# Expert 0's weights in two halves, and three moved steps of the attention, in an eight-core macaron block

## The chip, the cores and the metric

The kernel runs on all eight cores of one Trainium2 chip, one sequence of 512 tokens on each, with no exchange between cores. The metric is device time in microseconds (us) of the slowest core: the median of three runs of the kernel before is 146.63 us (146.49 to 146.76).

## The reference

Each core computes a feed-forward part (FFN), an attention part, and the feed-forward part again, each added to the running rows `x` of 512 tokens by 128 features. Cut to what matters:

```python
x = x + 0.5 * ffn(layernorm(x))
x = x + attn(layernorm(x))
x = x + 0.5 * ffn(layernorm(x))

def ffn(x):
    probs = softmax(x @ gate_w.T + gate_b)          # 8 experts, the best 2 per token
    h = relu(einsum('nd,edh->neh', x, w1) + b1)     # 128 -> 512
    y = einsum('neh,eho->neo', h, w2) + b2          # 512 -> 128
    return einsum('ne,neo->no', dense_gate, y)

def attn(x):
    q, k, v = rms_norm(x) projected to 8 heads of 16
    q, k = [1, t, t (x) t / sqrt 2] of q and k      # second order Taylor features
    return (q @ (k.T v)) / max(q @ sum(k), eps) @ w_out
```

## The kernel before, in words

All eight experts are computed for all tokens, and the gate of those not chosen is zero. The products have 32-bit precision from reduced passes: every operand is split into a high part, rounded by ScalarE, and a low part, which VectorE (or GpSimd) makes by subtraction, and a product is three matmuls, high by high, high by low, low by high (`three`, and `mm1`).

The tokens are two halves of 256 (g = 0, 1). Their rows are normalised, transposed on TensorE (`transpose_xn`), rounded (`round_xT`) and split (`split_xT`). `LN1`, `LN_ATTN` and `LN2` name the three normalisations, +1 that of half 1. A feed-forward part (`ffn`, with FFN1 and FFN2) is a loop over units u: `mm1(u)` makes one bank of hidden values, ScalarE rounds it (`round_h`), VectorE splits it (`split_h`), and `mm2` of the unit three back (LAG) multiplies it by the second weights. Each engine has its own loop, and the tables `PROJECT_UNIT`, `HI_UNIT` and `POOL_LO` and the lines `if u == ...` in `misc`, `after_split`, `before_split` and the ScalarE loop say what else is done in which unit. So the order on every engine is written out by hand, and semaphores tie the engines together.

The first weights of each expert lack one feature, the last, whose row is subtracted from all others by a matmul with the matrix `less_last` (`project_weights`, line 914). For experts 0 and 1 the bias is added there, by four small matmuls with `b1_col` (line 920). For experts 2 to 7 the bias is transposed (`transpose_bias`), split into `b1r` (lines 599 and 1459), and the DMA queue of SyncE (SP) writes it into the last row of the weights (`place_bias`, line 416). SP's own order is: the tokens and small tensors, the weights of part numbers 2, 1 and 3 (part 2e is expert e's first weights, 2e+1 its second; part 0 is loaded from ScalarE's queue), the bias's high part, which waits for `b1_hi`, its low part, which waits for `b1_lo`, and then parts 4 to 9, the attention's weights and parts 10 to 15:

```python
load_part(3)
place_bias(0)
place_bias(1)
for e in (2, 3, 4):
    load_part(2 * e)
    load_part(2 * e + 1)
```

In the opening, TensorE runs eight filler matmuls, the projection of expert 0 (512 columns into the bank Q), the bias transpose into DEN, the bias of expert 0, a filler, the transposes of half 0, three fillers and unit 0. Behind unit 0 follow the transposes of half 1, unit 1, expert 1's projection, unit 2 and expert 2's projection, which waits for part 4.

Between FFN1 and FFN2 lies the attention. Keys and values of a 128-token chunk are copied by ScalarE (`copy_kv`), their second-order products made by GpSimd (`key_pairs`, line 552) and VectorE (`key_features`, lines 1320 to 1323), summed over tokens (`sum_keys`), transposed and placed (`place_kvA`, `place_kvB`). Query forms (`query_forms`) are matmuls whose squares ScalarE makes. `heads_den` gives the denominators, whose reciprocals VectorE makes (`invert_den`), `heads_out` the numerators, `divide` their quotient and `project` the product with the output weights, which `add_attention` (line 1311) adds to x. For half 0 this happens between the parts, for half 1 in the first units of FFN2. The residual sum of FFN1 is `add_ffn` (line 1304), and `transpose_raw` (line 871) transposes x of half 1 right behind it. The banks of TensorE's results are few: DEN serves as hidden bank, as bank of the bias transpose and of denominators, Q as projection, keys and row bank, and in FFN2's first eight units the hidden values have two banks only.

## Time and profile before

| | us |
|---|---|
| median of 3 runs | 146.63 |
| the profiled execution, its own time | 146.29 |
| its span on the slowest core (core 0) | 144.2 |
| spans of the eight cores | 143.4 to 144.2 |
| TensorE busy on core 0 | 137.7 (95%) |
| VectorE | 100.6 (70%) |
| ScalarE | 69.9 (49%) |
| GpSimd | 47.8 (33%) |

The profiled execution is 0.34 us under the median of the runs. Its own time is 2.1 us more than the span, which runs from the first to the last instruction. The mean granted clock of TensorE is 1.000 on every core. A busy TensorE is not one at its peak, since matmuls are pipelined and their ends are modelled; a row marked x2 holds two passes of one matmul. PE is TensorE, PEld its weight load, DVE VectorE, ACT ScalarE, POOL GpSimd, SPq the DMA queue of SyncE.

### The profile page before, as it was taken

Reading aid. Unit: us, or ns where it says so; the run is one execution under the profiler, and the core shown is the slowest. Engines: PE = TensorE matmul, PEld = TensorE weight load, DVE = VectorE, ACT = ScalarE, POOL = GpSimd, SP = SyncE. Lnnn points to the kernel's source line nnn. Section 1 sums busy time; section 2 is a strip of 40 time slices with the busy share of each in tenths; the row PEclk is TensorE's granted clock in tenths of the full one; section 3 lists DMA queues with packets and bytes.
Section 4 is the critical chain, followed back from the end, with each engine's and each line's share of the span. In section 5 each row is a group of like instructions: output and inputs, shape, how many; then the busy total and the mean of one; then the engine's idle time right before and its main releaser. Section 6 shows DMA issues by size and latency. Waiting matters only on the chain.

```text
span 144.2 us, 2865 instructions; the slowest of 8 cores (143.4 to 144.2 us)
## 1 busy us (share of the span) xinstructions
PE 137.7 (95%) x1038; PEld 117.5 (81%) x1038; DVE 100.6 (70%) x256; ACT 69.9 (49%) x141; POOL 47.8 (33%) x73
## 2 busy tenths in 40 slices
PE   6999999999999999998899999999799999999992
PEld 6687977777789999987778678689799998788991
DVE  2649996575876866976794655997599747557482
ACT  3146648776764654353665164163434544343410
POOL 7507223346296394349340010001222014032130
DMA  3569897282010251230000000005000056300102
GB/s 110 108 180 232 211 293 198 29 170 60 0 41 9 36 62 41 41 36 0 0 5 0 0 5 2 5 2 57 16 5 0 5 88 106 102 15 22 36 0 73
DMA packets 10119, 8.65 MB, mean 60 GB/s; under 512 B 1458, under 2 KB 8306, under 8 KB 10106
## 3 DMA queue, kind: packets, MB, share of 16 engines
q1 hardware_dynamic: 9962, 8.22, 25.9%
q10 hardware_dynamic: 144, 0.26, 0.5%
q8 instruction: 8, 0.13, 0.4%
q14 instruction: 5, 0.04, 0.1%
HBM read 8.16 MB, written 0.29 MB: 59 GB/s over the span
## 4 chain that ended last, share of the span: by engine, by line
PE 72%; issue 16%; DVE 5%; POOL 4%; ACT 1%; POOLq 0%; DVEq 0%
PE z L796 6%; PE y L776 5%; PE y L777 5%; PE y L775 5%; PE z L801 5%; PE z L797 5%; PE N L775 3%; PE Q L914 3%; PE N L776 3%; PE N L777 3%; PE y L1101 3%; PE DEN L801 2%; PE DEN L796 2%; PE DEN L797 2%; PE N L991 2%
## 5 line engine op out<-in xcount | busy, mean ns | idle before, releaser
L594 ACT ACTIVATE hh<-z 128x512 fp32r<-128x512 f32 x46 | 27.6, 599 | 34.3 <-PE z L801 34.0
L1152 DVE SCALAR_TENSOR_TENSOR hl<-z,hh 128x512 fp32r<-128x512 f32 x46 | 31.5, 687 | 16.9 <-ACT hh L594 16.3
L524 POOL TENSOR_TENSOR acc<-acc,gy 128x256 f32<-128x256 f32 (+1 forms) x18 | 16.6, 924 | 40.0 <-DVE gy L1176 40.0
L775 PE MATMUL y<-hh,w2h 128*128 128x256 f32 (+1 forms) x72 | 24.2, 336 | 0.0
L796 PE MATMUL z<-xTh,w1h 128*128 128x256 f32 (+1 forms) x76 | 22.4, 313 | 0.3 <-DVE w1l L1299 0.3
L776 PE MATMUL y<-hl,w2h 128*128 128x256 f32 (+1 forms) x72 | 21.9, 304 | 0.0
L777 PE MATMUL y<-hh,w2l 128*128 128x256 f32 (+1 forms) x72 | 21.9, 304 | 0.0
L797 PE MATMUL z<-xTh,w1l 128*128 128x256 f32 (+1 forms) x76 | 21.6, 303 | 0.0
L801 PE MATMUL z<-xTl,w1h 128*128 128x256 f32 (+1 forms) x76 | 18.1, 303 | 0.0
L1152 DVE SCALAR_TENSOR_TENSOR hl<-DEN,hh 128x512 fp32r<-128x512 f32 x18 | 12.4, 690 | 7.8 <-ACT hh L594 7.6
L594 ACT ACTIVATE hh<-DEN 128x512 fp32r<-128x512 f32 x18 | 10.8, 600 | 11.0 <-PE DEN L801 10.8
L516 POOL TENSOR_TENSOR w2l<-stage,w2h 128x512 fp32r<-128x512 f32 x8 | 10.3, 1295 | 16.7 <-ACT w2h L646 16.7
L796 PEld LDWEIGHTS z<-xTh,w1h 128*128 128x128 f32 x76 | 14.3, 188 | 1.9 <-issue 0.6
L470 POOL TENSOR_TENSOR rstd<-var,mhalf 128x2 f32<-128x2 f32 x6 | 4.2, 700 | 33.1 <-DVE var L1206 27.1
L775 PEld LDWEIGHTS y<-hh,w2h 128*128 128x128 f32 x72 | 13.5, 188 | 1.9 <-issue 0.7
L776 PEld LDWEIGHTS y<-hl,w2h 128*128 128x128 f32 x72 | 13.6, 189 | 1.7 <-issue 1.2
L797 PEld LDWEIGHTS z<-xTh,w1l 128*128 128x128 f32 x76 | 14.3, 188 | 0.7
L777 PEld LDWEIGHTS y<-hh,w2l 128*128 128x128 f32 x72 | 13.6, 188 | 0.7
L801 PEld LDWEIGHTS z<-xTl,w1h 128*128 128x128 f32 x76 | 12.1, 188 | 0.7
L775 PE MATMUL N<-hh,w2h 128*128 128x256 f32 (+1 forms) x32 | 10.8, 339 | 0.0
L776 PE MATMUL N<-hl,w2h 128*128 128x256 f32 (+1 forms) x32 | 9.8, 308 | 0.0
L777 PE MATMUL N<-hh,w2l 128*128 128x256 f32 (+1 forms) x32 | 9.8, 307 | 0.0
(233 smaller groups left out, 283.2 us busy)
## 6 DMA issues: line engine op xcount, KB each, us to landing
stage<-in_w SPq DMA_DIRECT2D x15, 256.0 KB, 6.7
gate<-gates_dr SPq DMA_DIRECT2D x14, 128.0 KB, 4.5
gate<-gates_dr SPq DMA_DIRECT2D x6, 256.0 KB, 5.5
stage<-in_w ACTq DMA_DIRECT2D x1, 256.0 KB, 3.4
x<-in_x SPq DMA_DIRECT2D x2, 128.0 KB, 3.0
out<-x SPq DMA_DIRECT2D x2, 128.0 KB, 1.7
phq<-in_wkv SPq DMA_DIRECT2D x1, 128.0 KB, 6.6
phq<-in_wq SPq DMA_DIRECT2D x1, 64.0 KB, 6.1
```

What stands on the lines that cost most here:

```text
L516: pool.tensor_tensor(part_lo[n][rows], stage[rows, n, :], part_hi[n][rows].bitcast(F32), ALU.subtract).then_inc(w_lo[n], 1)
L524: pool.tensor_tensor(acc[:, tokens(q)], acc[:, tokens(q)], gy[:, q % 2, 0:width(q)], ALU.add).then_inc(acc_done, 1)
L594: act.activation(hh[:, v % RING, :], z_of(v), ACT.Relu).then_inc(h_hi, 1)
L775: pe.matmul(out, a_hi, b_hi, start=start, stop=False)
L776: pe.matmul(out, a_hi, b_lo, start=False, stop=False)
L777: return pe.matmul(out, a_lo, b_hi, start=False, stop=stop)
L796: pe.matmul(out[:, cc * w:(cc + 1) * w], w1h[:, e, col], x_hi, start=(cc == 0), stop=False)
L797: pe.matmul(out[:, cc * w:(cc + 1) * w], w1l[:, e, col], x_hi, start=False, stop=False)
L801: mm = pe.matmul(out[:, cc * w:(cc + 1) * w], w1h[:, e, col], x_lo, start=False, stop=(cc == len(cols) - 1))
L914: mm = pe.matmul(projected(e), less_last[:, :], stage[:, 2 * e, :], start=True, stop=(e >= COLUMN_EXPERTS))
L1101: pe.matmul(y[:, 0, 0:P], filler[:, :], filler[:, :], start=True, stop=True)
L1152: dve.scalar_tensor_tensor(hl[:, v % RING, :], z_of(v), 0.0, hh[:, v % RING, :].bitcast(F32), ALU.max, ALU.subtract).then_inc(h_lo, 1)
```

## The change

1. Expert 0's first weights are made in two column halves of 256, the first in bank Q, the second in the second y bank (`project_first`, `round_first`, `split_first`). Unit 0 needs the first half only, unit 1 both. The second half comes behind the transposes of half 0. The bias transpose stands behind it, its rounding behind ScalarE's two weight roundings, and its split in `after_split` of unit 0. The transposes of half 1 move from unit 0 to unit 1. Two fillers go.
2. `key_features(0, 0)` moves from FFN1's last units to behind `add_ffn`, the statistics and the raw split.
3. `heads_den(0)` moves ahead of `query_forms(1, 0)`.
4. `project(1)` moves ahead of unit 5 of FFN2, `add_attention(1)` and its statistics from unit 5 to 4, the normalisation from unit 6 to 5, GpSimd's step with it.

```diff
@@ -368,6 +368,12 @@
         def sum_of(i):
             return Q_tok if i == 2 * NH - 1 else M_tok
+        def first_columns(a):
+            return slice(a * CU * P, (a + 1) * CU * P)
+
+        def first_bank(a):
+            return (Q_bank, y[:, 1, :])[a][:, 0:CU * P]
+
         def source_of(n):
             return projected(parts[n][1]) if parts[n][0] == 1 else stage[:, n, :]
@@ -565,14 +571,14 @@
                             attention_lo(LO_UNITS.index(u))
                         if u == 29:
                             inverse_deviation(LN_ATTN)
-                    elif u == 6:
+                    elif u == 5:
                         inverse_deviation(LN2 + 1)
                     for q in range(len(ORDER)):
                         if ffn_of(q) == f and gate_unit(q) == u:
                             add_gated(q)
                     if f == FFN1 and u == 27:
                         for n in range(PARTS):
-                            pool.wait_ge(w_lo[n], 1)
+                            pool.wait_ge(w_lo[n], 2 if n == 0 else 1)
                         pool.memset(phk[:, :, :, FA + FB_ONE + 1:FF], 0.0).then_inc(attn_cst, 1)
                         pool.memset(numA, 0.0).then_inc(attn_cst, 1)
                         pool.memset(denA, 0.0).then_inc(attn_cst, 1)
@@ -644,6 +650,10 @@
                 else:
                     act.wait_ge(w_loaded[n], 16)
                 act.activation(part_hi[n][rows], source_of(n)[rows, :], ACT.Copy).then_inc(w_hi[n], 1)
+
+            def round_first(a):
+                act.wait_ge(w_projected[0], a + 1)
+                act.activation(w1h[:, 0, first_columns(a)], first_bank(a), ACT.Copy).then_inc(w_hi[0], 1)
             def scale_weights(step):
@@ -714,7 +724,7 @@
                         if ffn_of(q) == f and PAIR_UNITS[i] == u:
                             copy_rows(i)
                     if f == FFN1:
-                        if u == 0:
+                        if u == 1:
                             round_xT(LN1 + 1)
                         if u == 3:
                             exps(0)
@@ -745,9 +755,10 @@
             act.dma_start(stage[:, 0, :], w1_d[0, :, :]).then_inc(w_loaded[0], 16)
             first_bias()
+            round_first(0)
+            round_xT(LN1)
+            round_first(1)
             round_bias()
-            round_part(0)
-            round_xT(LN1)
             ffn(FFN1)
             square(0, 0)
             act.wait_ge(raw_full, 1)
@@ -784,8 +795,12 @@
                     pe.wait_ge(w_lo[2 * e], 1)
                     if e == COLUMN_EXPERTS:
                         pe.wait_ge(b1_placed, 32)
+                if v == 2:
+                    pe.wait_ge(b1_lo, 1)
                 need(pe, h_lo, last_in(Z_BANK, v) + 1)
                 opens = q in OPENING and k == 0
+                if v == 1:
+                    pe.wait_ge(w_lo[0], 2)
                 if opens:
                     pe.wait_ge(xT_hi, (LN1, LN2)[f] + g + 1)
@@ -896,10 +911,22 @@
                     mm = pe.transpose(M[0:QUAD + E, (c - c0) * P:(c - c0 + 1) * P], gates_hl[:, c, :].bitcast(F32), ident[:, :])
                 mm.then_inc(gT_full, 1)
+            def project_first(a):
+
+                if a == 0:
+                    pe.wait_ge(less_last_ready, 1)
+                    pe.wait_ge(w_loaded[0], 16)
+                    pe.wait_ge(b1_col_ready, 1)
+                pe.matmul(first_bank(a), less_last[:, :], stage[:, 0, first_columns(a)], start=True, stop=False)
+                for k in range(CU):
+                    mm = pe.matmul(first_bank(a)[:, k * P:(k + 1) * P], b1_col[:, 0, a * CU + k, :], ident[:, :],
+                                   start=False, stop=(k == CU - 1))
+                mm.then_inc(w_projected[0], 1)
+
             def project_weights(e):
-                if e == 0:
-                    pe.wait_ge(less_last_ready, 1)
+                if e == 1:
+                    pe.wait_ge(w_lo[0], 2)
                 elif e == 2:
                     pe.wait_ge(xT_lo, LN1 + 2)
                 elif e == 3:
@@ -912,9 +939,6 @@
                     pe.wait_ge(w_lo[2 * (e - 2)], 1)
                 pe.wait_ge(w_loaded[2 * e], 16)
                 mm = pe.matmul(projected(e), less_last[:, :], stage[:, 2 * e, :], start=True, stop=(e >= COLUMN_EXPERTS))
-                if e == 0:
-                    transpose_bias()
-                    pe.wait_ge(b1_col_ready, 1)
                 if e < COLUMN_EXPERTS:
                     for k in range(KC):
                         mm = pe.matmul(projected(e)[:, k * P:(k + 1) * P], b1_col[:, e, k, :], ident[:, :],
@@ -1047,6 +1071,9 @@
                     if f == FFN2 and u == 1:
                         pe.wait_ge(q_squared, QCH)
+                    if f == FFN2 and u == 5:
+                        pe.wait_ge(gT_plain, 2)
+                        project(1)
                     if u < UNITS:
                         mm1(f * UNITS + u)
                     misc(f, u)
@@ -1062,7 +1089,7 @@
                     if ffn_of(q) == f and PAIR_UNITS[i] == u:
                         gate_rows(i)
                 if f == FFN1:
-                    if u == 0:
+                    if u == 1:
                         transpose_xn(LN1 + 1)
                     if u == 2:
                         logits(0)
@@ -1085,9 +1112,6 @@
                         heads_out(1)
                     if u == 3:
                         transpose_gates(1)
-                    if u == 5:
-                        pe.wait_ge(gT_plain, 2)
-                        project(1)
                     if u == 7:
                         transpose_xn(LN2 + 1)
                     if u == 8:
@@ -1103,10 +1127,12 @@
             pe.wait_ge(filler_ready, 1)
             keep_busy(8)
             pe.wait_ge(ident_ready, 1)
-            project_weights(0)
+            project_first(0)
             keep_busy(1)
             transpose_xn(LN1)
-            keep_busy(3)
+            project_first(1)
+            transpose_bias()
+            keep_busy(1)
             ffn(FFN1)
             transpose_acc(1)
             transpose_last(1)
@@ -1125,8 +1151,8 @@
             transpose_xn(LN_ATTN + 1)
             query_forms(0, 4)
             transpose_kv()
+            heads_den(0)
             query_forms(1, 0)
-            heads_den(0)
             heads_out(0)
             query_forms(1, 1)
             pe.wait_ge(wo_loaded, 16)
@@ -1298,6 +1324,11 @@
                 dve.wait_ge(w_hi[n], 1)
                 dve.tensor_tensor(part_lo[n][rows], source_of(n)[rows, :], part_hi[n][rows].bitcast(F32),
                                   ALU.subtract).then_inc(w_lo[n], 1)
+
+            def split_first(a):
+                dve.wait_ge(w_hi[0], a + 1)
+                dve.tensor_tensor(w1l[:, 0, first_columns(a)], first_bank(a), w1h[:, 0, first_columns(a)].bitcast(F32),
+                                  ALU.subtract).then_inc(w_lo[0], 1)
             def add_ffn(r, g):
                 dve.wait_ge(res_full, r + 1)
@@ -1402,6 +1433,10 @@
             def after_split(f, u):
                 if f == FFN1:
                     if u == 0:
+                        dve.wait_ge(b1_hi, 1)
+                        dve.tensor_tensor(b1r[:, 1, :], DEN[0:E * KC, 0:P], b1r[:, 0, :].bitcast(F32),
+                                          ALU.subtract).then_inc(b1_lo, 1)
+                    if u == 1:
                         split_xT(LN1 + 1)
                         router_weights()
                     if u == 7:
@@ -1425,15 +1460,13 @@
                         statistics(LN_ATTN)
                     if u == 29:
                         normed(LN_ATTN)
-                    if u == 35:
-                        key_features(0, 0)
                 else:
                     if u in (1, 2):
                         invert_den(HC + u - 1)
-                    if u == 5:
+                    if u == 4:
                         add_attention(1)
                         statistics(LN2 + 1)
-                    if u == 6:
+                    if u == 5:
                         normed(LN2 + 1)
                     if u == 7:
                         split_xT(LN2 + 1)
@@ -1455,16 +1488,16 @@
             dve.wait_ge(x_loaded[1], 16)
             statistics(LN1 + 1)
             normed(LN1)
-            dve.wait_ge(b1_hi, 1)
-            dve.tensor_tensor(b1r[:, 1, :], DEN[0:E * KC, 0:P], b1r[:, 0, :].bitcast(F32), ALU.subtract).then_inc(b1_lo, 1)
-            split_part(0)
+            split_first(0)
             split_xT(LN1)
             normed(LN1 + 1)
+            split_first(1)
             ffn(FFN1)
             add_ffn(RES1 + 1, 1)
             statistics(LN_ATTN + 1)
             dve.wait_ge(raw_hi, 1)
             dve.tensor_tensor(xTl[:, half(1)], M[:, 0:TH], xTh[:, half(1)].bitcast(F32), ALU.subtract).then_inc(raw_lo, 1)
+            key_features(0, 0)
             key_features(0, 1)
             for c in range(HC):
                 key_features(1, c)
```

How the instructions stand, at three places. In all lists of the changed kernel the line numbers are its own: 1299 became 1330, 1235 became 1261, 1215 became 1241, 1152 became 1178, 1459 became 1437. First VectorE in the opening; `w1l` is the low part of expert 0's first weights, `b1r` the split bias, `hl` the low part of a unit's hidden values. Before:

```order
L1459 TENSOR_TENSOR b1r<-DEN,b1r 32x128 [waits b1_hi]
L1299 TENSOR_TENSOR w1l<-Q,w1h 128x512 [waits w_hi0]
L1235 TENSOR_TENSOR xTl<-M,xTh 128x256 [waits xT_hi]
L1215 TENSOR_SCALAR xn<-x,mv,rstd 128x127 [waits rstd_ready]
L1215 TENSOR_SCALAR xn<-x,mv,rstd 128x127
L1152 SCALAR_TENSOR_TENSOR hl<-z,hh 128x512 [waits h_hi]
```

In the changed kernel:

```order
L1330 TENSOR_TENSOR w1l<-Q,w1h 128x256 [waits w_hi0]
L1261 TENSOR_TENSOR xTl<-M,xTh 128x256 [waits xT_hi]
L1241 TENSOR_SCALAR xn<-x,mv,rstd 128x127 [waits rstd_ready]
L1241 TENSOR_SCALAR xn<-x,mv,rstd 128x127
L1330 TENSOR_TENSOR w1l<-y,w1h 128x256 [waits w_hi0]
L1178 SCALAR_TENSOR_TENSOR hl<-z,hh 128x512 [waits h_hi]
L1437 TENSOR_TENSOR b1r<-DEN,b1r 32x128 [waits b1_hi]
```

The bias split has moved from ahead of the weights' split to behind the first unit's split. SP's queue in the same stretch stands as before, here of the changed kernel (`stage` is the landing place of the weights, the last two rows are parts 4 and 5):

```order
L414 DMA stage<-in_w 128x512
L416 DMA stage<-in_w 128x4x128 x2
L422 DMA w1h<-b1r 1x24x128 [waits b1_hi]
L422 DMA w1l<-b1r 1x24x128 [waits b1_lo]
L414 DMA stage<-in_w 128x512
L416 DMA stage<-in_w 128x4x128
```

So the loads of parts 4 and up follow a wait for b1_lo in both kernels, and what moved is the step that sets it.

Second, VectorE at the end of FFN1 (`stage<-kv` are the key features, `x<-M,x` the residual sum). Before:

```order
L1176 SCALAR_TENSOR_TENSOR gy<-y,b2c,gate 128x256 [waits acc_done,row_loaded0,y_part]
L1322 TENSOR_TENSOR stage<-kv 128x8x8 [waits kv_copied]
L1323 SCALAR_TENSOR_TENSOR stage<-kv 128x8x16
L1304 SCALAR_TENSOR_TENSOR x<-M,x 128x256 [waits res_full]
L1190 BN_STATS stats<-x 128x6 [waits res_ready]
```

In the changed kernel:

```order
L1202 SCALAR_TENSOR_TENSOR gy<-y,b2c,gate 128x256 [waits acc_done,row_loaded0,y_part]
L1335 SCALAR_TENSOR_TENSOR x<-M,x 128x256 [waits res_full]
L1216 BN_STATS stats<-x 128x6 [waits res_ready]
L1216 BN_STATS stats<-x 128x6
L1218 MEMSET idle 128x1 [waits ln_step]
L1221 BN_AGGR mv<-stats 128x2 x2
L1227 TENSOR_SCALAR flat<-mv 128x2 [waits ln_step]
L1229 SCALAR_TENSOR_TENSOR var<-mv,flat 128x2 [waits flat_ready]
L1499 TENSOR_TENSOR xTl<-M,xTh 128x256 [waits raw_hi]
L1353 TENSOR_TENSOR stage<-kv 128x8x8 [waits kv_copied]
```

The two rows of key features that stood ahead of the sum now stand behind the statistics and the raw split.

Third, VectorE in units 4 to 6 of FFN2 (`x<-M,x` is the sum of the attention of half 1, `xn` the normalised rows, `acc` and `gy` gate products). Before:

```order
L1176 SCALAR_TENSOR_TENSOR acc<-y,b2c,row_pair 128x256 [waits res_full,row_ready,y_part]
L1152 SCALAR_TENSOR_TENSOR hl<-z,hh 128x512 [waits h_hi]
L1311 TENSOR_TENSOR x<-M,x 128x256 [waits res_full]
L1190 BN_STATS stats<-x 128x6 [waits res_ready]
L1190 BN_STATS stats<-x 128x6
L1192 MEMSET idle 128x1 [waits ln_step]
L1195 BN_AGGR mv<-stats 128x2 x2
L1206 TENSOR_SCALAR var<-mv 128x2 [waits ln_step]
L1152 SCALAR_TENSOR_TENSOR hl<-z,hh 128x512 [waits h_hi]
L1215 TENSOR_SCALAR xn<-x,mv,rstd 128x127 [waits rstd_ready]
L1215 TENSOR_SCALAR xn<-x,mv,rstd 128x127
L1176 SCALAR_TENSOR_TENSOR gy<-y,b2c,row_pair 128x256 [waits acc_done,res_full,row_ready,y_part]
```

In the changed kernel:

```order
L1342 TENSOR_TENSOR x<-M,x 128x256 [waits res_full]
L1216 BN_STATS stats<-x 128x6 [waits res_ready]
L1216 BN_STATS stats<-x 128x6
L1218 MEMSET idle 128x1 [waits ln_step]
L1221 BN_AGGR mv<-stats 128x2 x2
L1232 TENSOR_SCALAR var<-mv 128x2 [waits ln_step]
L1202 SCALAR_TENSOR_TENSOR acc<-y,b2c,row_pair 128x256 [waits res_full,row_ready,y_part]
L1178 SCALAR_TENSOR_TENSOR hl<-z,hh 128x512 [waits h_hi]
L1241 TENSOR_SCALAR xn<-x,mv,rstd 128x127 [waits rstd_ready]
L1241 TENSOR_SCALAR xn<-x,mv,rstd 128x127
L1178 SCALAR_TENSOR_TENSOR hl<-z,hh 128x512 [waits h_hi]
L1202 SCALAR_TENSOR_TENSOR gy<-y,b2c,row_pair 128x256 [waits acc_done,res_full,row_ready,y_part]
```

The sum and statistics now stand ahead of the gate product of the first block and unit 5's split, and unit 6's split ahead of the second gate product.

## Rows read from the trace of the kernel before

**Rows 1.** page, section 2: TensorE's busy tenths in 40 slices of the span
```profile
PE   6999999999999999998899999999799999999992
```

**Rows 2.** spans and mean granted clock of the cores, core 7
```profile
core 7: 143.5 us, clock 1.000
```

**Rows 3.** chain of waits, core 0, 0 to 20 us: start, us, what
```profile
4.91 1.71 PE Q L914 x2
...
10.20 0.31 PE N L864 x2
...
12.06 0.89 PE y L920 x8
...
13.66 0.86 PE N L914 x2
```

**Rows 4.** timeline, core 0, opening: start, us, engine, line, operation [idle before]
```profile
7.16 0.28 DVE L1459 TENSOR_TENSOR b1r<-DEN,b1r 32x128 fp32r<-32x128 f32 x1 [0.77 <-ACT b1r L599]
...
8.04 0.74 SPq L416 DMA_DIRECT2D w1l<-b1r  x1
...
8.82 0.51 SPq L408 DMA_DIRECT2D stage<-in_w  x1
...
9.23 0.39 PE L796 MATMUL z<-xTh,w1h 128*128 128x256 f32 x1 [0.30 <-DVE w1l L1299]
...
10.23 0.60 ACT L594 ACTIVATE hh<-z 128x512 fp32r<-128x512 f32 x1 [1.50 <-PE z L801]
...
10.87 0.69 DVE L1152 SCALAR_TENSOR_TENSOR hl<-z,hh 128x512 fp32r<-128x512 f32 x1 [0.85 <-ACT hh L594]
```

**Rows 5.** issue to landing of expert 2's first weights: core 0, then core 1
```profile
DMA to landing us min/median/max: 3.8/3.8/3.8
...
DMA to landing us min/median/max: 3.0/3.0/3.0
```

**Rows 6.** timeline, core 7, expert 2's projection
```profile
12.79 1.10 PE L914 MATMUL N<-stage,less_last 128*128 128x512 f32 x2
```

**Rows 7.** timeline, core 0, end of the first feed-forward part
```profile
64.71 3.66 POOL L552 TENSOR_TENSOR stage<-kv 128x896 f32<-128x896 f32 x2
...
66.07 0.48 DVE L1176 SCALAR_TENSOR_TENSOR gy<-y,b2c,gate 128x256 f32<-128x256 f32 x1 [2.14 <-PE y L777]
...
66.60 1.91 DVE L1323 SCALAR_TENSOR_TENSOR stage<-kv 128x128 f32<-128x128 f32 x1
...
68.43 0.41 DVE L1304 SCALAR_TENSOR_TENSOR x<-M,x 128x256 f32<-128x256 f32 x1
...
68.90 0.44 PE L871 MATMUL M<-ident,x 128*128 128x128 f32 x2 [0.87 <-DVE x L1304]
...
69.37 0.39 ACT L754 ACTIVATE xTh<-M 128x256 fp32r<-128x256 f32 x1 [0.71 <-PE M L871]
...
69.97 0.42 DVE L1467 TENSOR_TENSOR xTl<-M,xTh 128x256 fp32r<-128x256 f32 x1
```

**Rows 8.** timeline, core 0, around the denominators of half 0
```profile
77.02 0.45 ACT L703 ACTIVATE stage<-DEN 128x128 f32<-128x128 f32 x2 [0.60 <-PE DEN L999]
...
77.11 0.38 PE L775 MATMUL z<-nTh,wu_h 128*128 128x256 f32 x1
...
77.35 0.69 ACT L694 ACTIVATE phq<-z,bias 128x512 f32<-128x512 f32 x1
```

**Rows 9.** timeline, core 0, second feed-forward part
```profile
96.05 0.41 DVE L1347 TENSOR_TENSOR stage<-N,stage 128x256 f32<-128x256 f32 x1
...
97.51 0.60 PE L1042 MATMUL M<-wo,stage 128*128 128x128 f32 x4
...
98.95 0.41 DVE L1311 TENSOR_TENSOR x<-M,x 128x256 f32<-128x256 f32 x1
...
101.84 0.44 PE L864 MATMUL M<-ident,xn 128*128 128x128 f32 x2 [0.90 <-DVE xn L1215]
...
102.73 0.42 DVE L1235 TENSOR_TENSOR xTl<-M,xTh 128x256 fp32r<-128x256 f32 x1
```

## The prediction

> **What bounds the kernel now.** I began with the page. TensorE is busy for 90% or more of every slice from 3.6 to 65 us [rows 1], so what the change is worth is read from TensorE's idle time and from whatever new idle time it gets, and a delay of TensorE before 14 us reaches the end whole. The spans come next: core 7 ends 0.7 us below core 0's 144.2 [rows 2]. I take core 0, the slowest, and check against core 7, whose opening runs earlier. Then the waits, read where they stand in the timeline: TensorE waits 0.30 us for the low half of expert 0's weights before the first unit [rows 4], 0.87 for VectorE's residual sum at the end of the first feed-forward part [rows 7], and 0.90 for VectorE's normalised rows in the second [rows 9]. The change touches all three.
>
> **Part 1, expert 0 in two halves.** The opening is a chain. The projection of 512 columns starts at 4.91 and takes 1.71 for what later takes 0.86 [rows 3], so this core's first passes run at half the later rate. Then come the bias passes, the rounding on ScalarE, VectorE's split, and unit 0 at 9.23 [rows 4]. With halves: 4.91, plus half of 1.71, plus two of four bias passes (half of 0.89, doubled for the slow stretch: 0.89), gives 6.65. A filler (0.22), the two token transposes (0.31), the second half's projection (0.43) and bias (0.45), the bias transpose and a filler (0.33, at 0.11 a pass) give 8.4. By then the first halves are rounded and split. Unit 0 starts **0.8 us earlier**, at 8.4.
>
> Where does it go? In front of unit 2 the token transposes of half 1 used to stand after unit 0; now they stand behind expert 1's projection, so their rounding is exposed. Unit 0 takes 0.7 when it is not interrupted (9.1), unit 1 waits for the second low half and takes 0.97 with the wait, as unit 0 did with its wait (10.1), expert 1's projection takes 0.86 + 0.89 (11.8). The rounding ends 0.47 + 0.38 after the transposes begin (as 68.90, 69.37 and 0.39 in [rows 7] show), at 12.7, and unit 2 with its wait ends at 13.7. Before, it ended at 13.66, where expert 2's projection starts [rows 3]. The gain of the first unit is gone before the third is done.
>
> Then the queue. SP issues, in this order, the bias row's high part (waits b1_hi), its low part (waits b1_lo), and only then the weights of experts 2 to 4. Before, b1_lo was there by 7.44 (7.16 and 0.28) and SP, still busy with the high part, was not held by it: the loads follow at 8.82 [rows 4]. Now b1_lo stands on VectorE behind the split of unit 0. That split starts 0.64 after ScalarE's rounding of the unit (10.23 to 10.87), which starts at 9.1: 9.74, its successor 0.64 later, 0.28 for the bias, so b1_lo comes at 10.66 instead of 7.44. One issue of 0.78 (8.04 to 8.82) follows: expert 2's load is issued at **11.5 instead of 8.8**. It landed 3.8 us after its issue on core 0, where earlier loads were still in flight, and 3.0 on core 1 [rows 5]. With a queue that is now empty ahead of it I take 3.4, between the two: 14.9. TensorE is there at 13.7 and stands until then. Cost on core 0 against 13.66: 0.05 for the semaphore and +1.25; with 3.0 it is +0.85, with 3.8 +1.65. Core 7 started this projection at 12.79 [rows 6]. The first halves wait for the bias column, which no core has much before 5 us, so its new opening is hardly ahead of core 0's and its load, too, comes at about 14.9: +2.1 on a span of 143.5, so 145.6, just above core 0's 144.2 + 1.25. For the slowest core I book **+1.4** (0.9 to 2.2). The later loads move too, by some 2.6 us, but they are not waited for anywhere in the rows; expert 3's projection comes five microseconds after expert 2's.
>
> **Part 2, key features of half 0.** VectorE's L1323 takes 1.91 us because GpSimd's pair products run until 68.37; the residual sum starts behind it at 68.43 and TensorE's transposes at 68.90 after 0.87 idle [rows 7]. Without the two steps in front, the sum follows the gate product (ends 66.55) and its four transposes (0.5), at 67.1, and TensorE goes straight on at 68.03. The next link is ScalarE: its square of the query forms comes first (0.6, to 68.66), then it rounds the raw rows by 69.05 instead of 69.76, and VectorE, no longer busy with statistics then, splits them by 69.5 instead of 70.39. TensorE's key products wait for these two, the first for 69.05 behind a query form that ends at 69.03, the third for 69.5. So it gets back its idle time, −0.85. The moved steps cost VectorE some 0.5 and fit in before the keys of half 1 are copied. What could eat it is GpSimd: the statistics now run while its product still does. The row nearest to them, L1176 at 66.07, is not stretched (0.48, as alone), L1323 is. The Trainium skill (SBUF — State Buffer, Who interferes with whom) says that a VectorE instruction with at most one SBUF input, outside the 2-port modes, does not contend with GpSimd, and one with two SBUF inputs does; L1323 agrees, and by it the statistics run free and the sum keeps −0.85. If they were blocked like L1323, they would start at 68.4 and the split would end at 70.0: −0.4. I book **−0.85**, by L1176, bounds −0.9 and −0.4.
>
> **Part 3, denominators first.** TensorE had transposed the sums and had a query form (from 77.11) to do while ScalarE placed them (77.02 to 77.47) [rows 8]. Now the denominators are next and wait until 77.50: 0.4 idle. Their second part needs the square that ends at 78.04 (77.35 and 0.69), about when TensorE reaches it. Nothing downstream was waiting for the reciprocals: the output matmuls end after them. So **+0.4** (0 if it is hidden, 0.6 with a reload of weights after the wait).
>
> **Part 4, half 1's projection.** It moves before unit 5's six passes (0.7), from 97.51 to 96.8 [rows 9]; its input is ready by 96.46 (96.05 and 0.41). The residual sum then starts about 0.65 after the projection, at 97.5 instead of 98.95. Behind the statistics stand now the gate product and unit 5's split, so the normalised rows come at 100.4 instead of 101.8, and TensorE, there at 100.8, no longer stands 0.90. Late next is the low half of the tokens: VectorE has unit 7's split first (until 102.24), so it ends at 102.66 instead of 103.15, and unit 8 ends at 102.95 instead of 103.62. **−0.65** (−0.9 if the whole wait goes, −0.4 if it is only the shift of the low half).
>
> **Sum.** +1.4 − 0.85 + 0.4 − 0.65 = +0.3. With the loads of eight cores the slowest landing counts, not the middle one, which adds some 0.1: +0.4. The profiled execution took 146.29, the median of the runs is 146.63, 0.34 more. 146.63 + 0.4 = **147.0**. By the ends: 0.9 − 0.9 + 0 − 0.9 = −0.9, and 2.2 − 0.4 + 0.6 − 0.4 = +2.0. About 0.2%, 0.3 us, is what a measurement of this kernel can tell from no change.
>
> **Rivals.** *Fast landing, faster than before.* The load of expert 2 decides: with it 3.0 after issue or less on every core, part 1 costs under 0.9 and the moved steps win: 0.9 − 0.85 + 0.4 − 0.65 = −0.2, with 2.6 us −0.6: 146.0 to 146.4. For it: nothing else is in flight then, and core 1 shows 3.0. Against: core 0 shows 3.8, core 7's start of 12.79 leaves it the least slack, and the slowest of eight landings counts. Chance 0.25. *Statistics blocked.* Part 2 gives 0.4 only, +0.85 in all: 147.5. L1176 speaks against. Chance 0.08. *The clock falls in the new pause.* The mean granted clock is 1.00, the 2.4 GHz level, on core 7 [rows 2] as on the others, in spite of two waits of 0.9, but the new one is 1.2 to 2.2. The opening's passes took double until 6.62 (4.91 and 1.71) [rows 3]; if as much work again, some 5 us, ran at half rate, it would cost 2.7 us: 149.7. The Trainium skill (TensorE: Matmul & The Clock Gate, The HAM clock gate) has TensorE throttled again after idling, a rule against this change. No row shows a fall. Chance 0.05. *The change doesn't do what it says*: if unit 0's 0.8 us survived because the projection does not wait for its load, the sum is −1.9, 144.7; the order lists forbid it, 0.02. The forecast keeps 0.60, its own range 146.5 to 147.9.
>
> **Numbers.** Faster: 0.20 of the fast landing and 0.02: 0.22. Slower: 0.45 of the forecast, 0.08 and 0.05: 0.58. Within 0.2%: the rest of the forecast, 0.15, and 0.05 of the fast landing: 0.20. The range runs from the fast landing to the forecast with a late landing on one core, 146.1 to 148.1; clock and full gain are left out.
>
> **What would show it.** Unit 0 at about 8.4; SP's load of expert 2 at 11.5; a wait of TensorE for a load near 14; no wait at the raw transposes; a new one of 0.4 at the denominators, on ScalarE; none at the token transposes near 101. It is wrong if expert 2's projection starts before 14.3, if the raw transposes still wait, or if the granted clock falls.

## The result and the profile after

The changed kernel takes 150.28 us (median of 4 runs) against 146.56 (4 runs beside them): 1.0254 of the time before, 95% interval 1.023 to 1.0278. That is 3.7 us slower; the forecast was 147.0, the range 146.1 to 148.1.

I read the cores first. Span and mean granted clock of each core, changed kernel:

```profile
core 0: 144.2 us, clock 1.000
core 1: 144.6 us, clock 1.000
core 2: 144.7 us, clock 0.999
core 3: 147.4 us, clock 0.977
core 4: 147.7 us, clock 0.977
core 5: 145.5 us, clock 0.988
core 6: 146.1 us, clock 0.988
core 7: 146.2 us, clock 0.988
```

The cores at 1.00 are near the kernel before, where the eight cores took 143.4 to 144.2 us. The others come in two steps, 0.988 and 0.977, and are up to 3.5 us longer. Which cores they are changes from one execution to the next. In the profiled execution and three more (150.12 to 150.43 us), 19 of 32 cores stood at one of these two values, and at least one core at 0.977 each time. The time is that of the slowest core, so each of these executions paid the larger step. Here and below, counts and ratios leave out the few executions in which all cores of one die read a lower clock together, of the changed kernel one of 164.96 us. One more execution took 154.44 us and is not among the 32 cores either: it had three cores at 0.977 and one at 0.955, whose span was 152.7 us.

Where the clock falls shows in the page's slices (core 4, 40 slices of 3.7 us), beside [rows 1]:

```profile
PE   6895999999999999999998999999999999999992
...
PEclk9999559999999999999999999999999999999999
```

and finer in the stretches of the same core (busy time and count of each engine, then the granted clock as a fraction of 2.4 GHz, then the DMA's share and rate):

```profile
12.00:14.00 2.00, 0.93 (x6) 0.76 (x6) 0.96 (x4) 1.38 (x3) 1.28 (x6) 1.00 0.55 172
14.00:16.00 2.00, 1.29 (x3) 0.78 (x3) 1.29 (x2) 0.09 (x1) 0.00 (x0) 0.69 1.05 113
16.00:18.00 2.00, 2.00 (x9) 1.52 (x8) 0.00 (x0) 0.60 (x1) 0.00 (x0) 0.50 0.93 274
18.00:20.00 2.00, 2.00 (x10) 2.00 (x11) 1.37 (x7) 0.29 (x1) 0.00 (x0) 0.50 0.97 245
20.00:22.00 2.00, 2.00 (x10) 1.76 (x10) 1.59 (x5) 0.95 (x3) 0.97 (x1) 0.60 0.81 230
22.00:24.00 2.00, 2.00 (x13) 1.48 (x11) 1.90 (x9) 1.17 (x2) 0.32 (x1) 1.00 0.90 270
```

From 16 to 20 us TensorE runs at the lower of its two levels, 1.2 GHz, and the stretches of 0.69 and 0.60 on either side hold some of both levels. What is missing from full speed there is 2.00 x (0.31 + 0.50 + 0.50 + 0.40) = 3.4 us, which is this core's 3.5 us over core 0. The cores at 0.988 lose half of it (core 5: 2.00 x (0.44 + 0.41) = 1.7 us). In front of the fall stands the new wait for expert 2's weights. Timeline of core 4, start and duration, in brackets the idle time and what ended it:

```profile
14.71 1.98 PE L941 MATMUL N<-stage,less_last 128*128 128x512 f32 x2 [1.25 <-DMA stage<-in_w]
```

How that wait arises shows on core 0, whose clock stayed up (timeline, several engines; SPq is SP's queue):

```profile
8.02 0.37 PE L811 MATMUL z<-xTh,w1h 128*128 128x256 f32 x1
...
10.24 0.27 DVE L1437 TENSOR_TENSOR b1r<-DEN,b1r 32x128 fp32r<-32x128 f32 x1
...
10.54 0.74 SPq L422 DMA_DIRECT2D w1l<-b1r  x1
...
11.32 0.51 SPq L414 DMA_DIRECT2D stage<-in_w  x1
...
12.37 0.36 PE L811 MATMUL DEN<-xTh,w1h 128*128 128x256 f32 x1 [0.56 <-ACT xTh L618]
...
14.43 1.10 PE L941 MATMUL N<-stage,less_last 128*128 128x512 f32 x2 [1.13 <-DMA stage<-in_w]
```

Unit 0 starts 1.2 us earlier than in [rows 4], but core 0 had the latest opening of the eight there (unit 0 at 8.24 to 9.23 us); over all cores the median start went from 8.55 to 8.16, 0.4 us. VectorE makes the low half of the bias at 10.24 instead of 7.16, SP issues expert 2's load at 11.32 instead of 8.82, and TensorE stands 1.13 us. Before, there was no wait in this place on core 0. Over the eight cores the new wait is 0.99 to 1.52 us.

The three moves, core 0, to be laid beside [rows 7], [rows 8] and [rows 9]:

```profile
65.70 3.60 POOL L558 TENSOR_TENSOR stage<-kv 128x896 f32<-128x896 f32 x2
...
68.37 0.42 DVE L1335 SCALAR_TENSOR_TENSOR x<-M,x 128x256 f32<-128x256 f32 x1 [0.81 <-PE M L861]
...
68.83 0.49 DVE L1216 BATCH_NORM_STATS2 stats<-x 128x6 f32<-128x128 f32 x2
68.87 0.42 PE L886 MATMUL M<-ident,x 128*128 128x128 f32 x2
...
69.57 0.38 ACT L765 ACTIVATE xTh<-M 128x256 fp32r<-128x256 f32 x1
...
69.97 0.43 DVE L1499 TENSOR_TENSOR xTl<-M,xTh 128x256 fp32r<-128x256 f32 x1
...
77.04 0.45 ACT L713 ACTIVATE stage<-DEN 128x128 f32<-128x128 f32 x2 [0.60 <-PE DEN L1023]
...
77.63 0.64 PE L1038 MATMUL DEN<-phq,stage 128*32 128x128 f32 x16 [0.43 <-ACT stage L713]
...
97.99 0.42 DVE L1342 TENSOR_TENSOR x<-M,x 128x256 f32<-128x256 f32 x1 [0.39 <-PE M L1066]
...
101.33 0.38 PE L879 MATMUL M<-ident,xn 128*128 128x128 f32 x2
```

This core is 0.93 us late since the opening (expert 2's projection at 14.43 instead of 13.50), so a start at the old time means a gain. The raw rows' transposes (68.87) no longer wait, and VectorE now waits for TensorE, not TensorE for VectorE. The statistics take 0.49 us while GpSimd's product runs on until 69.30, as long as in the kernel before, where they began at 68.88 behind its end. The denominators have the new wait, 0.43 us on ScalarE's placed sums. The token transposes near 101 have lost their bracket of 0.90.

### The profile page after: what moved, and what is told of

It is laid out like the page before. It is cut to its first block, busy times and chain, and to the rows that moved or that the text cites. A ratio compares the mean times of both kernels' runs of the same rounds, so it can differ in the third digit from the quotient of the medians.

```text
span 147.7 us, 2866 instructions; the slowest of 8 cores (144.2 to 147.7 us)
## 1 busy us (share of the span) xinstructions
PE 140.1 (95%) x1036; PEld 119.9 (81%) x1036; DVE 98.8 (67%) x257; ACT 69.8 (47%) x142; POOL 47.7 (32%) x73
## 3 DMA queue, kind: packets, MB, share of 16 engines
HBM read 8.16 MB, written 0.29 MB: 57 GB/s over the span
## 4 chain that ended last, share of the span: by engine, by line
PE 78%; issue 6%; DMA 4%; DVE 4%; POOL 4%; ACT 1%; SPq 0%; POOLq 0%; DVEq 0%; ACTq 0%
PE z L811 7%; PE z L816 6%; PE z L812 6%; PE y L786 6%; PE y L788 6%; PE y L787 6%; PE N L786 3%; PE N L787 3%; PE N L788 3%; DMA x<-in_x 2%; PE DEN L816 2%; PE DEN L811 2%; PE DEN L812 2%; DMA stage<-in_w 2%; PE Q L941 2%
## 5 line engine op out<-in xcount | busy, mean ns | idle before, releaser
L811 PE MATMUL z<-xTh,w1h 128*128 128x256 f32 (+1 forms) x76 | 23.1, 321 | 0.1
L812 PE MATMUL z<-xTh,w1l 128*128 128x256 f32 (+1 forms) x76 | 22.1, 309 | 0.0
```

The source lines that it names most:

```text
L811: pe.matmul(out[:, cc * w:(cc + 1) * w], w1h[:, e, col], x_hi, start=(cc == 0), stop=False)
L812: pe.matmul(out[:, cc * w:(cc + 1) * w], w1l[:, e, col], x_hi, start=False, stop=False)
```

## The experiments

Each run stands as a ratio to the kernel before, timed beside it (medians 146.39 to 146.48), with its 95% interval. For a core I say "fallen" where its mean granted clock is 0.989 or less.

### Is it the late load, and is it the idle time?

**Loads first.** The changed kernel with SP's queue in another order:

```diff
-            place_bias(0)
-            place_bias(1)
             for e in (2, 3, 4):
                 load_part(2 * e)
                 load_part(2 * e + 1)
+            place_bias(0)
+            place_bias(1)
```

> The changed kernel, with one edit on SP: the weights of experts 2 to 4 are issued ahead of the two bias rows, whose low half is what came late. Theory Q (the late load opens the pause before expert 2's projection, and the clock falls in that pause): the load is issued by 6 instead of 11.3 us, the pause of 1.1 us before that projection is gone, every core's clock reads 0.998 or more, and the time is 145.3 to 146.3 us, that is 0.991 to 0.998 of the kernel before. Theory H (the clock falls because of the new opening itself, halves and transposes in another order, whatever is loaded): the pause is gone but some cores still read 0.988 or 0.977 and the time stays at 148 us or more (1.010 and up).

Measured 145.10 us, 0.9913 (0.990 to 0.9926), a little under the expected time. No core has fallen in any execution. Core 0 (timeline):

```profile
12.29 0.36 PE L811 MATMUL DEN<-xTh,w1h 128*128 128x256 f32 x1 [0.56 <-ACT xTh L618]
...
13.05 1.02 PE L941 MATMUL N<-stage,less_last 128*128 128x512 f32 x2
```

The new opening and its wait of 0.56 us are still there; only the wait for the load is gone. So the order of SP's queue alone turns 2.5% slower into 0.9% faster, and theory H falls.

**The wait filled.** The late load stays, and TensorE works while it waits. In `project_weights`:

```diff
                 elif e == 2:
+                    keep_busy(9)
                     pe.wait_ge(xT_lo, LN1 + 2)
```

> The changed kernel, with nine filler matmuls (0.11 us each, 1.0 us together) put on TensorE right in front of its wait for expert 2's weights. They take the place of idle time, the load is as late as in the changed kernel. Theory Q with the clock: expert 2's projection starts as late as in the changed kernel (14.3 to 14.8 us), but no core's clock falls, so the time is 146.5 to 147.5 us (1.000 to 1.007 of the kernel before), against 1.025 for the change. Rival (the late load costs by itself, or other waits make the clock fall, such as the 0.56 us for ScalarE's rounding two units earlier): cores at 0.988 and 0.977 remain and the time is 149 us or more.

Measured 147.06 us, 1.0059 (1.0034 to 1.0085); one core of 64 has fallen. Each filler is two passes, so nine take 2.0 us and not the 1.0 that I expected: expert 2's projection starts at 15.71 on core 0, 1.3 us later than in the changed kernel, and still the whole is 3.2 us faster than it. With five of them:

> The changed kernel with five filler matmuls in front of TensorE's wait for expert 2's weights. In the run with nine, each took 0.22 us (two passes of 0.11), 2.0 us together, and they outlasted the load; five take 1.1 us and end about when it lands. Theory Q (idle time of TensorE in that place makes the clock fall): expert 2's projection starts at 14.4 to 14.9 us, as in the changed kernel, no core's clock falls in most runs, and the time is 146.0 to 146.6 us (0.997 to 1.001 of the kernel before). Rival (a stall's rest of some tenths is enough): cores at 0.988 and 0.977 remain and the time is 148.5 us or more.

Measured 147.1 us, 1.0046 (1.002 to 1.0073): above what I expected, but none of 88 cores has fallen. What is left of the wait is 0.17 us on core 0, 0.43 at most and nothing on four cores. The expected time was read from core 0's span of 144; the slowest core of an execution had 144.8 to 146.4. These two runs separate the two costs. The late load by itself is still in them: 147.1 is 2.0 us more than with the loads first (145.1), 1.45 of it the later start of expert 2's projection on core 0 (14.50 against 13.05); the rest was not traced. With it, the whole change would cost +0.7 us. The other 3.2 us (150.28 less 147.1) come only where TensorE is idle in that wait.

**The late bias split alone**, in the kernel before. Unit 2 writes the bank that the split reads, so it waits for the split; the profile shows no idle time of TensorE there:

```diff
+                if v == 2:
+                    pe.wait_ge(b1_lo, 1)
...
-            dve.wait_ge(b1_hi, 1)
-            dve.tensor_tensor(b1r[:, 1, :], ...).then_inc(b1_lo, 1)
             split_part(0)
...
             def after_split(f, u):
                 if f == FFN1:
                     if u == 0:
+                        dve.wait_ge(b1_hi, 1)
+                        dve.tensor_tensor(b1r[:, 1, :], ...).then_inc(b1_lo, 1)
                         split_xT(LN1 + 1)
```

> The kernel before with one thing of the change alone: VectorE makes the low half of the bias rows behind the split of unit 0 instead of before it; expert 0 is made whole and nothing else moves. Theory Q: SP, which waits for it ahead of expert 2's weights, issues them at about 11.3 instead of 8.8 us, TensorE stands about 1 us before expert 2's projection, and on some cores the clock falls behind it: 148.5 to 150.5 us (1.013 to 1.027), most of the change's loss without its halves or moves. Theory H: the pause costs its own length alone, clocks stay at 1.00, and the time is 147.3 to 148 us (1.005 to 1.009).

Measured 152.34 us, 1.0394 (1.0374 to 1.0413), more than either theory gave. I had put SP's issue at 11.3 us as in the changed kernel; without halves unit 0 and its split are later, and SP issues at 12.66. The wait is 1.74 to 2.61 us in the profiled execution, and in the five executions together 35 of 40 cores have fallen, nearly all to 0.977. On core 5:

```profile
15.89 1.59 PE L916 MATMUL N<-stage,less_last 128*128 128x512 f32 x2 [2.61 <-DMA stage<-in_w]
```

So one moved VectorE instruction of 0.27 us makes more than the whole loss without halves or other moves. The sum comes out near it: 146.4 + 2.6 (the longest wait) + 3.4 (the clock's larger step) = 152.4.

### The moves, together and one by one

All three moves in the kernel before, without the halves:

> The kernel before with the three moves of the change alone (key features of half 0, denominators, half 1's projection), expert 0 made whole as before. By the prediction's terms: -0.85 + 0.4 - 0.65 = -1.1 us, 145.5 us, 0.9925 of the kernel before, all clocks at 1.00. If the key features' move gains nothing because the statistics stand behind GpSimd, -0.6 us or less (0.996). If the loss of the change came from the moves, 1.01 or more.

Measured 145.58 us, 0.9939 (0.9926 to 0.9952), -0.9 us. Then each alone. The key features:

```diff
-                    if u == 35:
-                        key_features(0, 0)
...
+            key_features(0, 0)
             key_features(0, 1)
```

> The kernel before with only the key features of half 0 moved behind the low half of the raw rows. Prediction's term: -0.85 us (0.9942 of the kernel before; bounds -0.9 to -0.4), TensorE's idle time of 0.87 us before the raw rows' transposes gone. Rival (the statistics stand behind GpSimd's product, or another engine gives the time back later): -0.4 us or less (0.997).

Measured 0.9946 (0.9931 to 0.9961), -0.8 us: the term holds. The denominators:

```diff
+            heads_den(0)
             query_forms(1, 0)
-            heads_den(0)
```

> The kernel before with only the denominators of half 0 put ahead of the first query form of half 1. Prediction's term: +0.4 us (1.0027), as a new wait of 0.4 us of TensorE for ScalarE's placed sums. Rival (the reciprocals come earlier and let the output matmuls and half 0's chain start earlier, so the wait is paid back): within 0.15 us of the kernel before or faster (0.999 to 1.001).

Measured 1.0051 (1.0036 to 1.0066), +0.7 us. The sign is right, the term too small. From the transposes of the sums (PE L999) to the second part of the output products (PE L1020) core 0 needs 4.86 us (76.21 to 81.07) instead of 4.34 (76.54 to 80.88), 0.52 more, of which 0.43 is the wait. Nothing gives it back: half 1's projection starts at 97.68 instead of 97.51, on a core whose transposes were 0.33 earlier, so 0.5 late. Half 1's projection, moved with its sum, statistics and normalisation (the diff shows TensorE's new lines):

```diff
             for u in range(UNITS + LAG):
+                    if f == FFN2 and u == 5:
+                        pe.wait_ge(gT_plain, 2)
+                        project(1)
                     if u < UNITS:
                         mm1(f * UNITS + u)
```

> The kernel before with only half 1's projection moved ahead of unit 5 of the second feed-forward part, and the residual sum, statistics and normalisation one unit earlier with it. Prediction's term: -0.65 us (0.9956; bounds -0.9 to -0.4), the wait of 0.90 us at the token transposes near 101 us gone. Rival (the moved steps delay the gate product and the split in front of them, and TensorE waits for these instead): -0.2 us or less (0.9986 and up).

Measured 0.9967 (0.9957 to 0.9978), -0.5 us, inside the bounds. The three alone add up to -0.6 and together gave -0.9, which the intervals allow. This run also holds an accident that is worth more than its number. In the profiled execution (149.92 us, which is not in the ratio) core 7 had the kernel before's opening, and expert 2's weights, issued at 7.53 us, took 6.7 us to land there, against 3.8 and 3.0 in [rows 5]. Its timeline row, then the stretches behind it:

```profile
14.39 2.05 PE L914 MATMUL N<-stage,less_last 128*128 128x512 f32 x2 [2.12 <-DMA stage<-in_w]
```

```profile
12.00:14.00 2.00, 0.28 (x3) 0.08 (x1) 0.13 (x1) 1.27 (x3) 0.56 (x1) 1.00 0.56 126
14.00:16.00 2.00, 1.60 (x3) 0.84 (x3) 1.72 (x3) 0.81 (x2) 1.86 (x9) 0.58 0.88 214
16.00:18.00 2.00, 2.00 (x10) 1.76 (x9) 0.16 (x2) 0.60 (x1) 0.44 (x2) 0.50 0.87 225
```

The span of that core was 147.8 us, the others' 142.2 to 143.6: a wait for a load, then a fall, with no part of the opening changed.

**Without the denominators' move**, loads first, halves and the two other moves:

> The changed kernel with the weights of experts 2 to 4 issued ahead of the bias rows (as in the run with the loads first, which took 145.1 us) and the denominators back behind the query form. Prediction's term for the denominators: 0.4 us less, 144.7 us (0.9885 of the kernel before). If their move was worth nothing or paid itself back: 145.0 to 145.3 us (0.991).

Measured 144.51 us, 0.9887 (0.9868 to 0.9905). It beats both kernels: 1.9 us less than before, 5.8 less than the change. Against 145.10 with the denominators moved, their move costs 0.6 us here.

**Halves alone**, with the loads first and none of the moves:

> The kernel before with expert 0's two halves alone, the bias rows issued behind the weights of experts 2 to 4 so that their load is early, and none of the three moves. By the prediction the 0.8 us of unit 0 are gone before the third unit: 146.4 us, 1.000 of the kernel before. By the trace of the run with the loads first (expert 2's projection at 13.05 on core 0 instead of 13.50) a part is kept: 145.9 to 146.1 us (0.997).

Measured 146.16 us, 0.9989 (0.9959 to 1.0019). The interval doesn't tell the time from no change. In the trace expert 2's projection starts at 12.99 instead of 13.50 on core 0, but over the eight cores it starts at 12.92 to 13.47, median 13.09, where the kernel before has 12.52 to 13.50, median 12.88: the halves gain nothing by the third unit. The load order alone, in the kernel before:

> The kernel before with only the order of SP's queue changed: the weights of experts 2 to 4 ahead of the two bias rows. TensorE does not wait for expert 2's weights in the kernel before on most cores, so theory: the same, 146.3 to 146.5 us (0.999 to 1.001), and no execution in which one core alone waits for that load, as core 7 did with 2.12 us in the profile of the run with the projection's move. Rival (the load order by itself gives part of what the halves' run showed): 146.1 us (0.998).

Measured 146.46 us, 1.0017 (0.9984 to 1.005): the same. In none of the 12 executions had a core fallen. Three of them took 147.9 us, each with one core at 145.8. One is the profiled one: on its core 0 the weights of expert 0, issued at 0.8 us, landed after 4.5 us instead of 3.4, TensorE waited 0.56 us for them, its projection of them took 2.05 us against 1.02 on core 1, and unit 0 started at 10.82 against 7.98. The reordered loads are not the cause, since the first of them was issued at 5.38, behind that landing, and two executions of the kernel before (148.03 and 148.14 us) have cores at 145.8 to 146.0 too. The granted clock of that core reads 1.000 all the same, so it doesn't show passes at half rate in the opening.

### Length or place of the idle time?

In the second feed-forward part of the kernel before, SP sends one row to DRAM once VectorE has split a certain unit, and TensorE waits for its landing:

```diff
+            sp.wait_ge(h_lo, UNITS + 9)
+            sp.dma_start(note_dr, ident[0:1, :]).then_inc(noted, 16)
             gate_rows(2)
...
+                    if f == FFN2 and u == 10:
+                        pe.wait_ge(noted, 16)
```

> The kernel before with one pause put into the second feed-forward part: SP waits for the split of unit 8 there (about 105.1 us), sends a 512-byte row to DRAM, and TensorE waits for its landing ahead of unit 10 (about 106.1 us). A pause of some 1.3 us, as long as the one of the change, but 90 us later. If the length of a pause alone decides: some cores' clocks fall, 149 us or more (1.018). If the place behind the opening decides: clocks stay at 1.00 and the time is 146.4 plus the pause less what other engines' lead gives back, 147.2 to 147.9 us (1.006 to 1.010).

Inconclusive: 146.48 us, 1.0001 (0.9981 to 1.0021), since the row had landed before TensorE came. With 10 and 11 in place of 9 and 10:

> As the run with the later pause, with SP waiting for the split of unit 9 (about 107.9 us) and TensorE ahead of unit 11 (107.5 us): a pause of some 2.6 us, as long as the longest one behind the late bias split. If length decides, all or nearly all cores' clocks fall: 151.5 us or more (1.035). If the place decides: clocks at 1.00 and 148.3 to 149.2 us (1.013 to 1.019).

Measured 147.91 us, 1.0097 (1.0059 to 1.0135); the wait came out at 1.31 to 1.38 us instead of 2.6, and none of 48 cores has fallen. With 11 and 11:

> The kernel before with the same kind of pause as in the run with the longer pause, which came out at 1.3 us and left all clocks at 1.00: SP now waits for the split of unit 10 and TensorE again ahead of unit 11, so the pause should be 2.3 to 2.7 us. Near the opening a pause of 2.0 to 2.6 us made the clock fall on nearly all cores. If length decides with the place held equal: falls on most cores, 151.5 us or more (1.035). If the place behind the opening decides: all clocks at 1.00 and 146.4 plus the pause and 0.2: 148.9 to 149.4 us (1.017 to 1.020).

Measured 150.37 us, 1.0254 (1.021 to 1.0298). The wait was 2.73 to 2.80 us, and 24 of 48 cores have fallen, all to 0.988 or 0.989. Core 0, then core 1, of one execution (timeline), and a stretch of core 1:

```profile
110.12 0.39 PE L800 MATMUL z<-xTh,w1h 128*128 128x256 f32 x1 [2.73 <-DMA note_dr<-ident]
...
109.47 0.39 PE L800 MATMUL z<-xTh,w1h 128*128 128x256 f32 x1 [2.79 <-DMA note_dr<-ident]
```

```profile
110.00:112.00 2.00, 2.00 (x11) 2.00 (x11) 0.67 (x2) 0.60 (x1) 0.00 (x0) 0.50 0.04 8
```

Core 0 kept 0.998, core 1 fell, with waits that differ by 0.06 us. Neither pure answer holds. A long wait makes the clock fall far from the opening too, so place alone isn't it; but 2.7 us there hit half the cores at the smaller step, where 1.7 to 2.6 us behind the opening hit 35 of 40, nearly all at the larger, and 1.3 us there none, where 1.0 to 1.5 us behind the opening hit 5 of 8. So length counts in both places, and behind the opening less is enough. What of the opening makes the difference stays open. The changed kernel has a gap of 0.56 us some 2 us ahead of its wait (the row at 12.37), which no run took out; the runs that fell at 1.74 to 2.61 us have no such gap.

## Why the prediction was wrong

The step that failed is the clock. The sum books nothing for the clock in the new pause, and the rival *the clock falls in the new pause*, which has it, got a chance of 0.05 and was left out of the range. The runs showed in its place a cost of 3.2 us (150.28 against 147.1 with the wait filled), with 19 of 32 cores fallen. The rival's mechanism and place were right, and its price of 2.7 us came close (3.4 on a core that takes the larger step; 149.7 against 150.28). I argued from the two waits of 0.9 us in the kernel before that left the clock at 1.00, and from "no row shows a fall". Both say nothing of a wait of 1.0 to 1.5 us shortly behind the opening. And I had the rule that the slowest core decides, used it for 0.1 us of landing, and not for the fall: with over half of the cores fallen, each of the four executions had at least one core on the larger step.

The Trainium skill (TensorE: Matmul & The Clock Gate, The HAM clock gate) has TensorE throttled by default and after idling. The trace agrees in this: behind waits of 1.08 to 1.52 us the granted clock of five cores fell (to 0.50 to 0.56 in their lowest stretch of 2 us), while three cores with waits of 0.99, 1.13 and 1.32 us kept it.

Point by point:

- **Part 1, the opening.** Unit 0 came at 8.02 on core 0 where 8.4 was forecast, but core 0's late opening was taken for all cores: the median gain is 0.4 us, not 0.8. It was gone by the third unit, as said.
- **Part 1, the queue.** Forecast: issue at 11.5, landing 3.4 later, a wait of about 1.2 on core 0. Trace: 11.32, 3.0, and 1.13. The mechanism was right in each link. With the wait filled, part 1 cost +1.6 (+0.7 for the whole, less the -0.9 of the moves), where +1.4, or +1.5 with the slowest landing, was booked.
- **Part 2**, -0.85: the run gives -0.8. The statistics were not held by GpSimd (0.49 us at 68.83, as long as without it).
- **Part 3**, +0.4: the run gives +0.7 (interval 0.5 to 1.0), and leaving the move out with the loads first gives 0.6, the upper bound. The wait was right (0.43), the rest of the 0.52 in the trace is 0.1 of other delay; the remainder isn't explained.
- **Part 4**, -0.65: the run gives -0.5, and the whole wait of 0.90 went.
- **The sum without the clock**, 147.0: with the wait filled the change measures 147.1. That is +0.7 beside 146.43, where +0.4 on 146.63 was forecast, so the two times meet in part by luck. Nearly all of the miss is the clock.

## What to carry to other kernels

A wait at the head of a queue holds what stands behind it: before moving the producer of such a wait, list the queue's later entries and put those that somebody needs soon in front. A new idle stretch of TensorE is not priced by its length alone; near the opening of this kernel, one of a microsecond cost three more, and on eight cores the chance is that of the unluckiest. A few filler products in the wait (here five, 1.1 us) kept the clock, though they don't bring the load earlier. And a gain read from one core of one execution can be that core's luck: look at all eight.

## What the runs showed of the hardware

The lost time comes in two sizes, some 1.7 us (clock 0.988) and 3.4 us (0.977); one core of the changed kernel, at 0.955, lost some 7. Waits of the same length in the same place (1.13 us on cores 0 and 3 of the changed kernel) leave one core at 1.000 and the other at 0.977, so the length of this wait alone does not settle it. The fall can also come after work has begun again: core 5 of the changed kernel waited 1.08 us until 14.24 and read 1.00 until 16 us, then 0.56 and 0.59 in the next two stretches of 2 us. And a core can fall by accident, behind a load that lands late: one of the 96 in the run of the projection's move.
